# Two transformer layers with experts: engine loops written out, with constant waits and addresses

**Trace summary.** The page is one execution under the profiler, slowest core; times in us unless marked ns, Lnnn a source line. Parts: engine busy times, 40 slices in busy tenths (PEclk is TensorE's granted clock), DMA queues, the critical chain, the costliest instruction groups (busy, mean ns, idle before and its releaser), DMA issues. The chain is left out here.

```text
span 1491.9 us, 32435 instructions
## 1 busy us (share of the span) xinstructions
PE 1287.8 (86%) x8628; PEld 752.6 (50%) x8629; DVE 1021.7 (68%) x3000; ACT 772.7 (52%) x1879; POOL 261.7 (18%) x267
## 2 busy tenths in 40 slices
PE   5598699999994658888888999898999989999997
PEld 4376477777663413366665444444444444444445
DVE  5734366665565898766665788787887878878843
ACT  4454344444443506644444665566655656556664
POOL 0077100000575067400001000111101111001130
PEclk9899899999997857999999999999999999999998
DMA  9611111111121013211111000000000000000001
GB/s 319 266 51 48 43 46 45 44 46 37 42 53 53 1 40 107 71 51 53 56 53 34 2 4 7 8 8 8 6 3 8 8 8 8 1 8 8 9 23 57
DMA packets 65040, 64.82 MB, mean 43 GB/s; under 512 B 11222, under 2 KB 56982, under 8 KB 64598
## 3 DMA queue, kind: packets, MB, share of 16 engines
q1 hardware_dynamic: 54428, 37.68, 8.3%
q0 software_dynamic: 10528, 26.23, 5.4%
HBM read 34.38 MB, written 29.23 MB: 43 GB/s over the span
## 5 line engine op out<-in xcount | busy, mean ns | idle before, releaser
L1256 ACT ACTIVATE arena<-PS 128x384 f32<-128x384 f32 (+3 forms) x768 | 347.4, 492 | 238.2 <-PE PS L1137 214.8
L1113 PE MATMUL PS<-arena 128*128 (+4 forms) x768 | 234.5, 339 | 42.2 <-DVE arena L1321 25.3
L1133 PE MATMUL PS<-arena 128*128 128x384 f16 (+3 forms) x768 | 259.4, 338 | 10.3 <-ACT arena L1256 9.1
L1134 PE MATMUL PS<-arena 66*128 66x384 f16 (+3 forms) x768 | 257.7, 336 | 0.0
L475 PE MATMUL PS<-weights,xeT 128*128 x710 | 188.6, 396 | 30.9 <-issue 13.6
L324 POOL DMA_INDIRECT gat<-slots_out,slot x64 | 60.5, 945 | 771.2 <-DVE X L930 564.4
L1341 DVE TENSOR_REDUCE maxima<-PS 128x1 f32<-128x512 f32 x256 | 160.1, 682 | 9.7 <-PE PS L1113 9.6
L1154 PE MATMUL PS<-arena 128*32 128x512 f32 (+3 forms) x1536 | 163.7, 498 | 0.4 <-ACT arena L1256 0.4
L1113 PEld LDWEIGHTS PS<-arena 128*128 128x128 f16 x768 | 74.8, 99 | 151.8 <-DVE arena L1321 36.1
L1133 PEld LDWEIGHTS PS<-arena 128*128 (+1 forms) x768 | 75.4, 98 | 150.4 <-ACT arena L1256 76.9
L313 POOL DMA_INDIRECT slots_in<-XN,slot x128 | 127.9, 1000 | 123.0 <-DVE slot L798 77.4
(11 more groups left out here) (174 smaller groups left out, 1893.6 us busy)
## 6 DMA issues: line engine op xcount, KB each, us to landing
slots_in<-gat POOLq DMA_DIRECT2D x2, 4608.0 KB, 29.5
xe<-slots_in SPq DMA_DIRECT2D x142, 64.0 KB, 1.8
slots_out<-ye SPq DMA_DIRECT2D x142, 64.0 KB, 1.6
arena<-in_w SPq DMA_DIRECT2D x8, 544.0 KB, 3.8
weights<-in_w_in SPq DMA_DIRECT2D x1, 3264.0 KB
arena<-in_b_in SPq DMA_DIRECT2D x1, 3264.0 KB
X<-in_x SPq DMA_DIRECT2D x4, 512.0 KB, 6.7
slots_in<-XN,slot POOLq DMA_INDIRECT x128, 2.2
```

The lines of the kernel that those rows point to most:

```text
L1113: fill(u, lambda: pe.matmul(PS[:, bank, 0:width], lt_hl[:, k, h, i * P:(i + 1) * P], lat_hi[:, bass.ds(b * SEQ + c * 512, width)], start=T ...
L1133: pe.matmul(where, lat_hi[:, keys], lt_hl[:, k, h, queries], start=True, stop=False)
L1134: mm = pe.matmul(where, lat_lo[0:RANK + 2, keys], lt_hm[0:RANK + 2, k, h, queries], start=False, stop=(lo > 0))
L1256: act.activation(prob1[j % 2][:, h, lo:lo + width], PS[:, e % 3, 0:width], ACT.Exp, scale=RANK ** -0.5).then_inc(exp1_done, 1)
```

**Timings so far.**

| | before |
|---|---|
| time, median of 3 runs | 1493.99 us (1493.19 to 1494.62) |
| span of the profiled execution | 1491.9 us |
| instructions in the profile | 32435 |
| TensorE busy | 1287.8 us, 86% |
| VectorE busy | 1021.7 us, 68% |
| ScalarE busy | 772.7 us, 52% |
| GpSimd busy | 261.7 us, 18% |
| HBM traffic over the span | 43 GB/s |

**Task.**

```python
x = L0_attn_x                                   # (4, 1024, 128)
xn = _layernorm(x, axis=-1)
x = x + _L0_attn_ref(xn, ...) + _L0_ffn_ref(xn, ...)
xn = _layernorm(x, axis=-1)
x = x + _L1_attn_ref(xn, ...) + _L1_ffn_ref(xn, ...)
# L0 attention: one head of 128, no mask
attn = softmax(einsum('bnd,bmd->bnm', q * 128 ** -0.5, k)); out = einsum('bnm,bmd->bnd', attn, v)
# L0 experts, width 408: top 2 of 8 by softmax(xf @ gate_w.T + gate_b)
h = silu((xf @ gw.T + gb) * (xf @ uw.T + ub)); acc + w[:, None] * (h @ dw.T + db)
# L1 attention: 16 causal heads over one latent of rank 64, values of 8 columns per head
latent = einsum('btc,rc->btr', hidden, basis_w)
lt = einsum('btr,hrs->bhts', latent, head_mats); att = einsum('bhts,bus->bhtu', lt, latent) / 8
y = (softmax(causal(att)) @ v) @ o_w.T + o_b
# L1 experts, width 352
h = silu(xt @ W1.T) * (xt @ W3.T); y = sum over top 2 of cw * (h @ W2.T)
```

**Change tried.** Every loop becomes straight-line code: `tile_loop` calls its body with a Python integer for each step, so that every wait count and address, except those that hang on an expert's number, is a constant. The copies to fixed places go: TensorE reads `XN`, `qT`, `v9` and `y1` where they lie, VectorE writes `XN` itself. The lone semaphore increments (`stand_alone`) go. Expert numbers are loaded 12 at a time into two sets of registers instead of 8 per 4 tiles in the loop and one at a time outside it. With them VectorE's matching hand-overs change, and GpSimd's fill of `v_rows` shrinks to its last columns.

```diff
-def tile_loop(eng, start, end, body, unroll=4, peel=2, tail=2, before=None, buffers=2):
-    assert (end - start - peel - tail) % unroll == 0 and (start + peel) % 2 == unroll % buffers == 0
-    for i in range(start, start + peel):
-        body(i, i % buffers)
-    with eng.Fori(0, (end - start - peel - tail) // unroll) as turn:
-        for x in range(unroll):
-            if before is not None:
-                before(unroll * turn + start + peel, x)
-            body(unroll * turn + start + peel + x, (start + peel + x) % buffers)
-    for i in range(end - tail, end):
+def tile_loop(start, end, body, buffers=2):
+    for i in range(start, end):
         body(i, i % buffers)
...
-                pe.transpose(PS[:, k, 0:P], xn_fixed[:, k, :], ident[:]).then_inc(s["xn_t"], 1)
+                pe.transpose(PS[:, k, 0:P], XN[:, n, :], ident[:]).then_inc(s["xn_t"], 1)
...
-                pe.wait_ge(q_ready, n + 1)
...
-                    mm = pe.matmul(PS[:, 2 * k + c, :], q_fixed[:, k, :], kT[:, bass.ds(b * TB + 4 * c, 4), :],
+                    mm = pe.matmul(PS[:, 2 * k + c, :], qT[:, n, :], kT[:, bass.ds(b * TB + 4 * c, 4), :],
...
         class Experts:
+            AHEAD = 12
...
-            def before(self, first, x):
-                self.place = x % 4
-                if x % 4 == 0:
-                    self.eng.load(self.registers, self.of[0:1, bass.ds(first + x - 2, 8)])
-                    self.values = [self.eng.snap(r).with_bounds(min_val=0, max_val=NE - 1) for r in self.registers]
-            def __call__(self, j, lead):
-                if isinstance(j, int):
-                    return self.eng.value_load(self.of[0:1, j:j + 1], min_val=0, max_val=NE - 1)
-                return self.values[self.place + 2 + lead]
+            def load(self, first):
+                count = min(self.AHEAD, NTILE - first)
+                if first >= NTILE or count <= 0:
+                    return
+                chosen = self.registers[first // self.AHEAD % 2][0:count]
+                self.eng.load(chosen, self.of[0:1, first:first + count])
+                for i, r in enumerate(chosen):
+                    self.values[first + i] = self.eng.snap(r).with_bounds(min_val=0, max_val=NE - 1)
+            def prepare(self, j):
+                if j % self.AHEAD == 4:
+                    self.load(j // self.AHEAD * self.AHEAD + self.AHEAD)
+            def __call__(self, j):
+                return self.values[j]
...
-            def copy_row(n, k):
-                act.wait_ge(s["xs_ready"], n + 1)
-                act.activation(XN[:, bass.ds(n, 1), :], xn_fixed[:, k, :].unsqueeze(1), ACT.Copy).then_inc(s["xn_ready"], 1)
...
-            def copy_q(n, k):
-                if not known_below(n, 2):
-                    act.wait_ge(s_done, n - 1)
-                act.activation(q_fixed[:, k, :], qT[:, bass.ds(n, 1), :], ACT.Copy).then_inc(q_ready, 1)
...
-                if not known_below(n, 2):
-                    dve.wait_ge(s["xn_t"], n - 1)
-                    dve.wait_ge(s["xn_ready"], n - 1)
-                dve.tensor_scalar(xn_fixed[:, k, :], X[:, bass.ds(n, 1), :], mean[:, bass.ds(n, 1)],
-                                  rstd[:, bass.ds(n, 1)], ALU.subtract, ALU.mult).then_inc(s["xs_ready"], 1)
+                dve.tensor_scalar(XN[:, n, :], X[:, n, :], mean[:, n:n + 1], rstd[:, n:n + 1], ALU.subtract, ALU.mult).then_inc(s["xs_ready"], 1)
...
-        def stand_alone(eng, counter):
-            eng.sem_inc(counter, 1)
...
-                    v0 = (j * HG + h) * (HD + 1)
+                    v0 = ((b * TB + j) * HEADS + g * HG + h) * (HD + 1)
...
-                                   v_rows[:, k, v0:v0 + 32], prob1[j % 2][:, h, lo - j * P:hi - j * P],
+                                   v_rows[:, v0:v0 + 32], prob1[j % 2][:, h, lo - j * P:hi - j * P],
...
-            def fix_values(q, k):
-                b, g = group_of(q)
-                if not known_below(q, 2):
-                    act.wait_ge(pv1_done, TB * (q - 1))
-                act.activation(v_fixed[k], v9[:, bass.ds(b * TB, TB), bass.ds(g * HG, HG), :],
-                               ACT.Copy).then_inc(v_ready, 1)
...
-                    mm = pe.transpose(PS[:, k, i * P:(i + 1) * P], y_fixed[:, k, i, :], ident[:])
+                    mm = pe.transpose(PS[:, k, i * P:(i + 1) * P], y1[:, 4 * n + i, :], ident[:])
...
-            def fix(n, k):
-                if not known_below(n, 2):
-                    act.wait_ge(y_t, n - 1)
-                act.activation(y_fixed[:, k, :, :], y1[:, bass.ds(4 * n, 4), :], ACT.Copy).then_inc(y_ready, 1)
```

More of the change, by code:

```diff
@@ L110, in two_layers @@
         rstd = sb("rstd", [P, NT])
-        xn_fixed = sb("xn_fixed", [P, 2, D])
         xnT = sb("xnT", [P, 2, P])
@@ L185, in two_layers @@
         at[0] = 0
-        y_fixed, yT, o_tmp = [carve(2 * 4 * P).rearrange("p (k i c) -> p k i c", k=2, i=4) for _ in range(3)]
+        yT, o_tmp = [carve(2 * 4 * P).rearrange("p (k i c) -> p k i c", k=2, i=4) for _ in range(2)]
         ROUNDS, SHARE = 8, W1 // 8
@@ L192, in two_layers @@
         lat_lo = carve(BATCH * SEQ // 2, F16)
-        v9 = carve(NT * HEADS * (HD + 1)).rearrange("p (n h c) -> p n h c", h=HEADS, c=HD + 1)
+        V_COLS = NT * HEADS * (HD + 1)
+        v_rows = carve(V_COLS + 32 - (HD + 1))
+        v9 = v_rows[:, 0:V_COLS].rearrange("p (n h c) -> p n h c", h=HEADS, c=HD + 1)
         lt_hl = carve(2 * HG * SEQ // 2, F16).rearrange("p (k h t) -> p k h t", k=2, h=HG)
@@ L210, in two_layers @@
             "p (k i c t) -> p k i c t", k=2, i=2, c=len(CH1))
-        V_COLS = TB * HG * (HD + 1)
-        v_rows = carve(2 * (V_COLS + 32)).rearrange("p (k c) -> p k c", k=2)
-        v_fixed = [v_rows[:, k, 0:V_COLS].rearrange("p (j h c) -> p j h c", j=TB, h=HG) for k in range(2)]
         oT = carve(SEQ)
@@ L219, in two_layers @@
         gb = sb("gb", [P, NE])
-        q_fixed = sb("q_fixed", [P, 2, P])
         nmax = sb("nmax", [P, 2])
@@ L262, in two_layers @@
         weights_hi, weights_split, xe_rest, hid_rest = (S(n) for n in "weights_hi weights_split xe_rest hid_rest".split())
-        names = ("stats mv var sd rstd xs_ready xn_ready xn_t xt_ready proj ev_act ev_dve route route_act "
+        names = ("stats mv var sd rstd xs_ready xn_t xt_ready proj ev_act ev_dve route route_act "
                  "route_pe routed scattered xe_t xeT_ready up_done pre_ready hid_ready hid_t "
@@ L270, in two_layers @@
         gathered_rows = [gat0, gat]
-        q_ready, s_done, max_done, exp_done, p_t, pT_ready, pv_done, rden_done, x_att0 = (
-            S(n) for n in "q_ready s_done max_done exp_done p_t pT_ready pv_done rden_done x_att0".split())
+        s_done, max_done, exp_done, p_t, pT_ready, pv_done, rden_done, x_att0 = (
+            S(n) for n in "s_done max_done exp_done p_t pT_ready pv_done rden_done x_att0".split())
         def moe_sp(sp, l):
@@ L296, in moe_sp @@
                 load(j, j)
-            tile_loop(sp, 0, NTILE, step, unroll=8, tail=5, buffers=4)
+            tile_loop(0, NTILE, step, buffers=4)
             for j in (NTILE - 2, NTILE - 1):
@@ L308, in route_pool @@
             pool.wait_ge(s["routed"], 1)
-            pool.wait_ge(s["xn_ready"], NT)
+            pool.wait_ge(s["xs_ready"], NT)
             pool.wait_ge(zeroed[l], 16)
@@ L358, in proj_pe @@
             transpose(0, 0)
-            tile_loop(pe, 0, NT, step, unroll=8, tail=6)
+            tile_loop(0, NT, step)
         def route_pe(pe, l):
@@ L417, in attention0_pe @@
             scores(first, 0)
-            tile_loop(pe, first, end, step)
+            tile_loop(first, end, step)
             values(end - 1, 1)
         class Experts:
+            AHEAD = 12
             def __init__(self, eng, l):
-                self.eng, self.of, self.place = eng, expert_of[l], None
-                self.registers = [eng.alloc_register("expert%d_%d" % (l, i)) for i in range(8)]
-            def before(self, first, x):
-                self.place = x % 4
-                if x % 4 == 0:
-                    self.eng.load(self.registers, self.of[0:1, bass.ds(first + x - 2, 8)])
-                    self.values = [self.eng.snap(r).with_bounds(min_val=0, max_val=NE - 1) for r in self.registers]
-            def __call__(self, j, lead):
-                if isinstance(j, int):
-                    return self.eng.value_load(self.of[0:1, j:j + 1], min_val=0, max_val=NE - 1)
-                return self.values[self.place + 2 + lead]
+                self.eng, self.of, self.values = eng, expert_of[l], {}
+                self.registers = [[eng.alloc_register("expert%d_%d_%d" % (l, half, i)) for i in range(self.AHEAD)]
+                                  for half in range(2)]
+            def load(self, first):
[11 more added lines that the diff above has]
+                return self.values[j]
         PARTS = [(0, 0), (0, 1), (1, 0)]
@@ L463, in up @@
             def up(j, k):
-                e = expert(j, 1)
+                e = expert(j)
```

(70 more changed lines are left out.)

**Estimate beforehand.** TensorE, busy 86% of the span, was taken to bound the kernel, so gains come from its gaps. Terms of 16, 11, 14, 6 and 4 us sum to 51, less 2 for overlapping edges: 1445 us, range 1412 to 1478.

**Effect.** New time over old: 0.9489, so faster.

| | before | after |
|---|---|---|
| time, median of 4 executions | 1494.3 us (1493.2 to 1495.3) | 1418.9 us (1415.7 to 1419.8) |
| ratio, 95% interval | | 0.9489 (0.9475 to 0.9502) |
| span of the profiled execution | 1491.9 us | 1417.9 us |
| instructions in the profile | 32435 | 26484 |

A forecast was written before the change was run, and what follows sets the result against it.

The forecast's parts named there:

- Second attention, 16 us from six turns at 2.6 us: Second attention's loop: VectorE stands still once per turn at the jump back, TensorE behind it; written out, 16 us go.
- Registers and dropped copies hold little: Whole kernel: dropped ScalarE copies hold little by themselves, ScalarE being 52% busy, and so do waits on registers; no size given.
- Second experts, 11 us: Second experts stage: TensorE idles 11 times on issue, 13.4 us, about as often as turns and register loads; 11 us taken.
- First experts, 6 us by analogy: First experts stage: same turns and register loads as in the second, but most of them covered; 6 us.
- First attention, 14 us: First attention: ScalarE's 14 waits per half put down to two loops of three turns each, 2.3 us a turn; 14 us.
- Projections and output, 4 us: Two projections and the output projection: six turns more and shorter hand-overs; 4 us.
- The other side, 70 us for fetching straight code: Instruction fetch falls behind; some 100 new packets cost TensorE 0.7 us each, 70 us against 51 won, 1513 us; slower 0.09.

**Why the prediction was right, and where its terms were off.**

The main cause, the largest single part of the 75 us, is that VectorE's jumps back in the second attention are gone: five jumps at 4.4 us, 22 us of the 31 that this stage won. With that loop written out on VectorE alone, and nothing else changed, the kernel took 1466.4 us instead of 1494.3, as much as with all four engines written out; on TensorE alone it took 1492.8 us. The second part is the load of expert numbers: with the old loads put back the finished kernel took 1435.5 us instead of 1418.9, 17 us. Copies and lone increments are 6 us, VectorE's register work in the second attention 5 us. The remaining 26 us, in the experts stages, the projections and the output, were not taken apart by an experiment.

The forecast was 1445 us, within 1412 to 1478; the measured 1418.9 us lies inside, near the low end. The gain forecast was 49 us and came out as 75. So the direction and the main mechanism were right, and the size of nearly every term was off. Point by point:

- *Second attention, 16 us from six turns at 2.6 us.* The mechanism was right: VectorE stands still at the jump, and TensorE behind it. The size was not: the stage won 30.8 us. There are five jumps in six turns, and each costs 4.4 us. The prediction priced a gap of at most 2.7 us by its own length. Behind each gap TensorE's granted clock was 0.50 for 3.4 to 6.8 us, and the same matmuls took longer; with the loop written out on VectorE alone TensorE was idle 13.9 us less and busy 12.8 us less. Section "Instruction fetch mechanics" of the Trainium skill's page "Runtime: NRT & Kernel Launch" says that instructions are prefetched in sequence, and that a taken branch to a target outside what is held waits for a fetch; by that rule short turns are cheap and long ones are not. The traces agree: in the second attention's loop VectorE's next instruction came 2.7 to 2.9 us behind each of the five branches, and in the experts stages, where its turns are shorter, 0.2 to 0.3 us.
- *Registers and dropped copies hold little.* Too low, and the prediction gave them no term. After taking the jumps out, the full steps 2 to 13 still took 525.7 us with registers (from a run with two long turns) and 520.9 us with VectorE written out: 5 us of register work. Putting the copies and lone increments back into the finished kernel cost 6.3 us, 4.2 of them in the second attention and 1.7 at the output. The three parts of the second attention, 21.8 us of jumps, 5 of registers and 4.2 of copies, add up to its 31 us.
- *Second experts, 11 us.* It won 21.1 us. The prediction took only the idle time of one TensorE matmul line that was named "issue". With old loads put back 12.8 us return, so the register loads, 16 groups of 8 and 14 single ones at the ends, were the larger part; the other 8.3 us are jumps and register work, which were not separated.
- *First experts, 6 us by analogy.* It won 10.6 us, 4.9 of them from the loads. In the kernel before, with 1 jump in this stage instead of 7, it took 215.4 us as it did with all of them (215.5), so the other 5.7 us are hardly jumps; register work is what is left, though no run shows it by itself.
- *First attention, 14 us.* It won nothing: 88.7 and 90.9 us before, 89.3 and 90.5 after. This is the one step that failed as a reading. Fourteen waits of ScalarE per half, up to 3.3 us, were put down to three turns; they are part of the rhythm of the tiles, which is the same in both kernels (4.38 us a tile in the first half, mostly 4.3 to 5.4 us in the second), and after the change the same 28 waits add up to 69.6 us.
- *Projections and output, 4 us.* They won 9.6 and 3.6 us. With the copies kept in straight code the projections take 66.7 and 58.0 us, as without them, so this is not the copies; jump and register parts were not separated.
- *The other side, 70 us for fetching straight code.* It did not come. The instruction queues moved 1.69 MB instead of 0.91, near the 2 MB forecast. The full steps of the second attention ran at some 43 us each, and TensorE waited for 1.1 us at the longest in them. The argument against it, that a body of 80 us (92 by the trace) ran with one gap per turn, held.

One stage was put 14 us too high and the others some 39 us too low. That the wrong 14 us brought the forecast nearer is luck: without them it would have been 1459 us, still within the range.

**What to carry to other kernels.**

Look for the engine whose jump stands in front of the bound engine. In the second attention it was VectorE's, and writing out that one program gave all that writing out four gave (28 us of the 75). Price a gap on TensorE by the gap and by the clock behind it, and test a wait against the loop's period (five times in ten steps, or in every tile?) before putting it down to the loop. If a loop must stay, a short turn can be cheaper than a long one. Make register loads few and put them well ahead of their use; the 17 us here came from both together.

**What the runs showed of the hardware.**

- A jump back costs little at the end of a short turn and 2.6 to 4 us at the end of a long one, and the length at which this sets in differs between the engines. The counts are of recorded instructions in a turn, register instructions among them. VectorE with 80 and with 260 went on 0.3 us behind its branch; with 314 and with 447 it took 2.8 us. ScalarE with 258 went on after 0.2 us; with 770 it took 2.6 us. TensorE with 1450 and with 1499 (instructions on its queue and matmuls together) was not held; with 1756 its branch took 3.35 us and with 4334 it took 3.86 us. So beyond the onset the stall hardly grows with the turn. The Trainium skill, page "Runtime: NRT & Kernel Launch", section "Instruction fetch mechanics", gives 512 instructions for most engines and 2048 for TensorE, refilled in blocks of 256. The order agrees; the stalls set in below both figures, and the recorded counts may leave instructions out.
- After an idle time of 2.7 us in an otherwise full stretch TensorE's granted clock stood at 0.50 for 3.4 to 6.8 us, and a matmul of 512 columns took 0.63 us instead of 0.38. In the kernel after, a stretch of 3.4 us at 0.51 came without a gap over 0.84 us before it.
- Loading 8 expert numbers into registers is recorded with 0.59 us on TensorE's queue, a single one with 0.30 us, and 12 with 0.85 us.
- Straight code of 26484 recorded instructions on all engines ran without a stall per fetched block that could be seen: TensorE's matmuls had no wait on "issue" in steps 2 to 15, and none of any kind over 1.1 us.
